# A graph network on one core: destinations' rows expanded by TensorE in edge order, attention gathering by permutation

## Chip, cores and metric

One Trainium2 chip, one core. The metric is device time of one execution in microseconds, median of several runs. Five engines work side by side: TensorE (PE), VectorE (DVE), ScalarE (ACT), GpSimd (POOL) and the SyncE queue (SP), which only issues DMAs.

## What is computed

A graph with 50,000 nodes of 64 values and 50,000 edges, sorted by destination. Cut to what matters:

```python
edge_index = stack([src, dst])                       # dst is sorted, src is not
h = maximum(layernorm(x), 0)
# first layer: three rounds of weighted neighbour sums
w = dinv[src] * edge_weight * dinv[dst]
y = h; acc = h / 4
for _ in range(3):
    y = segment_sum(y[src] * w[:, None], dst)
    acc = acc + y / 4
x = x + acc
h = maximum(layernorm(x), 0)
# second layer: attention of each source over its edges, then a GRU cell
feat = concatenate([h[src], edge_attr_16, h[dst]])    # 64 + 16 + 64
score = relu(feat @ W_att1.T + b_att1) @ W_att2.T + b_att2
alpha = softmax of score over the edges of one src
msg = segment_sum(alpha[:, None] * (h[dst] @ W_lin.T + b_lin), src)
out = x + where(src has edges, gru(h, msg), h)
```

## The kernel before, in words

A tile is 128 rows. There are NT = 392 node tiles and 392 edge tiles; `big` holds the nodes' rows, tile by tile.

**Prologue.** x is loaded into `big` and normed (`norm_all`, relus on ScalarE at L610), edge weights are summed to degrees on TensorE, and `dinv * h` is stored as table t_y0 (L1121, L404). Meanwhile the edge features and dst are put together in `edge_s` (L494) and stored as `t_edge` (L394), in edge order; VectorE waits for that store at L1049, as it reuses the place. `tables` counts the plans of the sweeps.

**Three sweeps** (class `Sweep`). GpSimd gathers the rows y[src] of an edge tile by an indirect DMA (L464), eight tiles to a chunk, into a ring of four chunks. VectorE writes weighted one-hots (`hots`, L1280) seven steps at a time: NQ = 112 batches of B = 7 steps per sweep, each step one (edge tile, node tile) pair. TensorE multiplies them (L841) and adds up destination tiles in PSUM; offsets and wait counts come from a table in `steps_t`. ScalarE scales the finished tiles (L636) and stores them as the next table (L639). During sweeps one and two VectorE also sorts the edges by source (`sort`, one piece in four of five batches); during sweep three `partial` (L1289 to L1293) adds up x, h and the first two sums into `big`, one group of eight tiles in every second batch, its operands loaded by SP (L425, L430).

**Second norm and edge rows**, after sweep three. VectorE adds the last sum (L1315), takes statistics (L1319), norms; ScalarE makes the relus (L663), VectorE the default output rows (L1328). SP stores per group of eight tiles x and h side by side into `t_xh`, h into `t_h2` and the default rows into out (L446 to L452). GpSimd meanwhile gathers all 392 tiles of edge rows from `t_edge` by the sorted permutation into `edge_s` (17 values per row), which also yields dst in source order.

**Attention**, in source order, NB = 56 batches of seven edge tiles. Per batch GpSimd gathers seven times x and h of the sources from `t_xh` (128 values) and seven times h of the destinations from `t_h2` (64 values), by lists that ScalarE stages (L668), and scatters seven output tiles (L468). `attention_step` is a pipeline over three batches: TensorE does `gru_products(s - 1)` (transposes L904, products with rhs_n L915) and then `layer_one(s + 1)` (transposes L883, per tile the products L895 with rhs1, L896 with the edge features' rhs_e and L897 with the bias row); ScalarE does `messages` (L680), tanh of the gates (L722), `features` (copies L691 to L696) and `factors` (L702, L705); VectorE scores, `evacuate` (L1413), maxima, running sums, new rows. At the end runs that cross partitions are mended by a tail of small operations.

Of the kernel before, what the change touches and what calls it, by code (L numbers as in the profile page):

```python
# [11 lines left out]
POOLE, ACTE, PEE = mybir.EngineType.Pool, mybir.EngineType.Activation, mybir.EngineType.PE  # L12
# [32 lines left out]
ROW = 20  # L45
# [6 lines left out]
def build(nc, x, src, dst, edge_attr, edge_weight, W_att1, b_att1, W_att2, b_att2, W_lin, b_lin,  # L52
          W_ih, b_ih, W_hh, b_hh, out):
    with ExitStack() as ctx:
# [25 lines left out]
        big = sb("big", [P, J * D])  # L80
        edge_s = sb("edge_s", [P, J * (ED + 1)])
# [4 lines left out]
        lst = sb("lst", [P, 2560])  # L86
        dst_r, dq_i, dq_f, ew_r, src_r = [lst[0:RT, k * 512:(k + 1) * 512] for k in range(5)]
        start_s, end_s = lst[:, 0:J], lst[:, J:2 * J]
        srcs_i, dsts_i, perm_i, scat_i = [lst[:, 2 * J + k * 406:2 * J + (k + 1) * 406].bitcast(I32) for k in range(4)]
# [8 lines left out]
        wst = sb("wst", [P, STEPS])  # L98
        iota_n = sb("iota_n", [P, P])
        node3 = sb("node3", [P, 3 * NT])  # L100
        dinv2, root, dlast = [node3[:, k * NT:(k + 1) * NT] for k in range(3)]
        rstd = sb("rstd", [P, NT])
        shift = sb("shift", [P, NT])
# [4 lines left out]
        dst_p = tl[:, 788:788 + J].bitcast(I32)  # L108
        y_two = sb("y_two", [P, 2 * GW])
        ring_w = edge_s[:, 4 * B * P:4 * B * P + IDLE + D]  # L110
        tail = edge_s[:, 4 * B * P + 4 * GW:4 * B * P + 6 * GW]
# [17 lines left out]
        st = [sb(f"st{h}", [P, 2 * B], I32) for h in range(2)]  # L129
        sst = [sb(f"sst{h}", [P, B], I32) for h in range(2)]  # L130
        ea7 = [work[:, 1792 + h * B * ED:1792 + (h + 1) * B * ED] for h in range(2)]
        eaT = [work[0:B * ED, 2016 + h * P:2016 + (h + 1) * P] for h in range(2)]
        ftS = [work[:, h * B * P:(h + 1) * B * P] for h in range(2)]
        q14 = [sb(f"q14_{h}", [P, 2 * B]) for h in range(2)]
        e14 = [sb(f"e14_{h}", [P, 2 * B]) for h in range(2)]
        score = [sb(f"score{h}", [P, B]) for h in range(2)]
        w_stage = sb("w_stage", [P, B * P])
# [10 lines left out]
        O2 = [carve(B * D) for h in range(2)]  # L148
# [5 lines left out]
        H2 = [scr[:, k * GW:(k + 1) * GW] for k in range(2)]  # L154
        OD = [scr[:, (2 + k) * GW:(3 + k) * GW] for k in range(2)]
        F = sb("F", [P, D + 1])
        q7 = [[sb(f"q7_{h}_{k}", [P, B]) for k in range(6)] for h in range(2)]
        st6 = [sb(f"st6_{h}", [P, B * 6]) for h in range(2)]
        row1 = sb("row1", [1, 3 * (P + 1)])
        row2 = sb("row2", [1, 2 * P])  # L160
        cT = sb("cT", [D + 1, P])
        co = sb("co", [D + 1, P + 1])
        fixr = sb("fixr", [P, D + 1])
        cbc = sb("cbc", [P, D + 1])
# [7 lines left out]
        XR = [w_stage[:, 0:GW], sb("xr1", [P, GW])]  # L172
        bcol = sb("bcol", [D, 1])
        rhs1 = sb("rhs1", [P, H1])
        rhs_e = sb("rhs_e", [B * ED, B * H1])
        w1e = sb("w1e", [ED, H1])
        b1row = sb("b1row", [1, H1])
# [23 lines left out]
        row_t = scr[0:1, 2 * NT + ROW * NQ + 2 * P:2 * NT + (ROW + 2) * NQ + 2 * P]  # L201
# [10 lines left out]
        ld_ea, ld_key, ld_w, ld_sorted, ld_dp = sem("ld_ea"), sem("ld_key"), sem("ld_w"), sem("ld_sorted"), sem("ld_dp")  # L212
        rows_ready, src_turned, src_listed = sem("rows_ready"), sem("src_turned"), sem("src_listed")
        sel_ready, sel_used, row_used, wst_ready = sem("sel_ready"), sem("sel_used"), sem("row_used"), sem("wst_ready")
        row_ready, ntc_ready, tops_ready, tops_used = sem("row_ready"), sem("ntc_ready"), sem("tops_ready"), sem("tops_used")
# [1319 lines left out]
```

## Time and profile before

| | |
|---|---|
| median of 3 runs | 4034.39 us (4033.27 to 4039.86) |
| profiled execution | 4040.38 us, its span 4038.5 us |
| busy: PE, DVE, ACT, POOL | 61%, 52%, 24%, 67% of the span |
| mean TensorE clock granted | 0.566 of 2.4 GHz |
| GpSimd's indirect DMAs | 1176 in the sweeps, 392 of edge rows, 784 + 392 in attention, 2 single |

Times of rows are microseconds from the span's start, means are nanoseconds. "idle before <- X" is how long an engine stood still ahead of an instruction and what ended that; a releaser "issue" is time in which it waited for nothing that the profile shows. DMA share is the mean busy share of the 16 DMA engines. Rows name tables without their number: t_y is any of the four, t_h is t_h2.

### The profile page before, as it was taken

The numbers are of one execution on the slowest core, as the hardware profiler recorded it, in microseconds if no ns is written. First come the engines' busy times: TensorE is split into PE (matmuls) and PEld (weight loads), VectorE is DVE, ScalarE is ACT, GpSimd is POOL, SyncE is SP. The second block draws the span as 40 slices with busy tenths as digits, with TensorE's granted clock in tenths as the row PEclk, the third lists the DMA queues.
The fourth block names the chain that finished last, engine by engine and source line by source line (L and its number), as shares of the span: only waits on it lengthen the run. The fifth ranks groups of instructions, "written<-read, shape, count | busy, mean of one in ns | idle before, by whom it ended". The sixth has DMA issues, their size and how long they took to land.

```text
span 4038.5 us, 49250 instructions
## 1 busy us (share of the span) xinstructions
PE 2460.5 (61%) x10329; PEld 1991.5 (49%) x10330; DVE 2089.8 (52%) x6848; ACT 965.8 (24%) x3441; POOL 2713.1 (67%) x2765
## 2 busy tenths in 40 slices
PE   2030777776777767777300001968877867887785
PEld 1020677775777757667300001646555645655563
DVE  7695655554555457767831100544554554555455
ACT  0191111111111111111035400322222232223222
POOL 0000777767777767777677777777777777777775
PEclk7555555555555555555555555676666676667666
DMA  9306222221222246667589801111111111111110
GB/s 156 47 1 132 47 52 52 52 49 42 54 50 52 57 79 131 138 132 142 126 169 210 178 7 19 32 33 31 31 31 32 31 31 32 32 31 31 32 31 17
DMA packets 725209, 265.60 MB, mean 66 GB/s; under 512 B 663654, under 2 KB 693149, under 8 KB 724929
## 3 DMA queue, kind: packets, MB, share of 16 engines
q1 hardware_dynamic: 484305, 136.69, 17.0%
q0 software_dynamic: 87872, 88.90, 9.7%
q10 hardware_dynamic: 152880, 38.54, 4.5%
q14 instruction: 125, 1.02, 0.1%
q8 instruction: 27, 0.44, 0.0%
HBM read 149.29 MB, written 119.27 MB: 66 GB/s over the span
## 4 chain that ended last, share of the span: by engine, by line
POOL 55%; issue 20%; PE 7%; DMA 5%; POOLq 1%; DVE 1%; ACT 1%; ACTq 0%; DVEq 0%
POOL edge_s L464 29%; POOL big L464 17%; POOL out_dram L468 9%; DMA edge_s<-t_y,srct_i 5%; PE psum L841 3%; PE psum L897 1%; PE psum L895 1%; PE psum L915 1%; PE psum L896 0%; PE psum L904 0%; POOLq L468 0%; PE psum L839 0%; POOLq L516 0%; DMA t_y<-y_two 0%; DVE edge_s L1280 0%
## 5 line engine op out<-in xcount | busy, mean ns | idle before, releaser
L464 POOL DMA_INDIRECT edge_s<-t_y,srct_i x1176 | 1165.0, 991 | 656.9 <-issue 589.4
L841 PE MATMUL psum<-edge_s 128*128 x4704 | 1089.8, 424 | 0.0
L841 PEld LDWEIGHTS psum<-edge_s 128*128 128x128 f32 x4704 | 1028.7, 330 | 16.1
L1280 DVE TENSOR_SCALAR edge_s<-iota_n,drel,wst 128x128 f32<-128x128 f32 x2352 | 644.1, 360 | 620.1 <-PE psum L843 614.2
L883 PE MATMUL psum<-ident,big 128*128 128x128 f32 x392 | 69.6, 330 | 772.5 <-DMA big<-t_h,st 772.5
L468 POOL DMA_INDIRECT out_dram<-scr,sst x392 | 401.6, 1025 | 138.6 <-issue 118.5
L464 POOL DMA_INDIRECT edge_s<-t_edge,lst x392 | 383.9, 979 | 148.7 <-issue 129.2
L464 POOL DMA_INDIRECT big<-t_xh,st x392 | 378.5, 966 | 125.2 <-issue 118.9
L464 POOL DMA_INDIRECT big<-t_h,st x392 | 374.7, 956 | 119.5 <-issue 117.9
L883 PEld LDWEIGHTS psum<-ident,big 128*128 128x128 f32 x392 | 53.2, 167 | 799.2 <-issue 786.6
L895 PE MATMUL psum<-rhs,work 128*128 128x144 f32 x784 | 307.9, 492 | 46.3 <-ACT work L696 46.3
L636 ACT ACTIVATE y_two<-psum,node 128x64 f32<-128x64 f32 x600 | 130.9, 329 | 773.4 <-PE psum L843 773.4
L839 PE MATMUL psum<-zeros_b 128*128 128x64 bf16 x336 | 78.0, 232 | 390.0 <-POOLq L526 238.7
L897 PE MATMUL psum<-b1row,ones 1*128 1x144 f32 x784 | 308.4, 491 | 0.0
L915 PE MATMUL psum<-rhs_n,big 128*128 128x320 f32 x784 | 301.9, 549 | 7.2 <-ACT big L683 3.1
L1413 DVE TENSOR_TENSOR big<-psum,bias_n 128x320 f32<-128x320 f32 x392 | 191.8, 491 | 200.6 <-PE psum L915 189.2
L636 ACT ACTIVATE edge_s<-psum,node 128x64 f32<-128x64 f32 x576 | 125.6, 329 | 613.2 <-PE psum L843 613.2
L839 PEld LDWEIGHTS psum<-zeros_b 128*128 128x128 bf16 x336 | 35.2, 105 | 459.3 <-issue 459.1
L1350 DVE SCALAR_TENSOR_TENSOR big<-psum,w2bc 128x144 f32<-128x144 f32 x392 | 100.9, 303 | 305.2 <-PE psum L897 278.4
L895 PEld LDWEIGHTS psum<-rhs,work 128*128 128x128 f32 x784 | 181.4, 288 | 149.0 <-issue 132.4
L896 PE MATMUL psum<-rhs_e,work 112*128 112x144 f32 x784 | 249.9, 418 | 0.0
L915 PEld LDWEIGHTS psum<-rhs_n,big 128*128 128x128 f32 x784 | 187.6, 248 | 114.0 <-issue 51.1
(325 smaller groups left out, 2953.5 us busy)
## 6 DMA issues: line engine op xcount, KB each, us to landing
work<-t_y SPq DMA_DIRECT2D x98, 256.0 KB
t_y<-y_two ACTq DMA_DIRECT2D x75, 256.0 KB, 2.6
edge_s<-t_y,srct_i POOLq DMA_INDIRECT x1176, 2.4
t_y<-edge_s ACTq DMA_DIRECT2D x72, 256.0 KB, 2.6
t_xh<-big SPq DMA_DIRECT2D x49, 256.0 KB, 4.6
t_xh<-scr SPq DMA_DIRECT2D x49, 256.0 KB, 4.3
t_h<-scr SPq DMA_DIRECT2D x49, 256.0 KB, 4.5
work<-in_x_dram SPq DMA_DIRECT2D x48, 256.0 KB
```

The costliest lines, as they stand in the source:

```text
L464: pool.indirect_dma_start(out=dst_ap, out_offset=None, in_=table, in_offset=bass.IndirectOffsetOnAxis(ap=idx, axis=0)).then_inc(s, 16)
L468: pool.indirect_dma_start(out=table, out_offset=bass.IndirectOffsetOnAxis(ap=idx, axis=0), in_=src_ap, in_offset=None, bounds_check=bound, ...
L636: S.activation(Y[m][:, i * D:(i + 1) * D], acc[:, (GC * m + i) * D:(GC * m + i + 1) * D], ACT.Copy, scale=scale[:, bass.ds(c, 1)]).then_in ...
L839: T.matmul(acc[:, bass.ds(off[2 * B], D)], zeros_b, zeros_b[:, 0:D], start=True, stop=False)
L841: T.matmul(acc[:, bass.ds(off[B + i], D)], hotf[m][:, i * P:(i + 1) * P], ring_w[:, bass.ds(off[i], D)], start=False, stop=False)
L883: mm = T.transpose(psT[i // 4][:, (i % 4) * P:(i % 4 + 1) * P], G4[k][:, i * 3 * D + D:(i + 1) * 3 * D], ident[:, :])
L895: T.matmul(o, ftS[h][:, i * P:(i + 1) * P], rhs1[:, :], start=True, stop=False)
L896: T.matmul(o, eaT[h][:, :], rhs_e[:, i * H1:(i + 1) * H1], start=False, stop=False)
L897: T.matmul(o, ones[0:1, :], b1row[:, :], start=False, stop=True).then_inc(at_h, 1)
L915: T.matmul(banks[i % 3][:, 0:5 * D], ftG[k % 2][:, i * P:(i + 1) * P], rhs_n[:, :], start=True, stop=True).then_inc(gr_m, 1)
L1280: v.tensor_scalar(hotf[m][:, i * P:(i + 1) * P], iota_n[:, :], drel[:, c:c + 1], wst[:, c:c + 1], ALU.is_equal, ALU.mult).then_inc(s.hot, 1)
L1413: v.tensor_tensor(gates[k % 2][:, i, :], banks[i % 3][:, 0:5 * D], bias_n[:, :], ALU.add).then_inc(gr_p, 1)
```

## The change

It is one kernel rewritten in several places.

- **Prologue.** `t_edge`, the load of the edge features and of dst in that layout, and VectorE's wait for the store are gone. The edge features are copied DRAM to DRAM into columns 64 to 79 of a new table `t_dst` (one row of 80 values per edge, in edge order) by SP after the sweeps' start. The destinations' numbers within their tiles are transposed on TensorE and stored as `t_rel`.
- **Sweep three.** `partial` runs in every batch; `second_norm` (add, statistics, and the norm by shifts and three Newton steps on VectorE, in four parts `LN2`) is laid into the last 50 batches; scale and shift are kept as columns 64 and 65 of `big`, whose rows are now 66 wide (`W2`), and stored with it as `t_xr` (`rows_store`).
- **After sweep three.** GpSimd gathers the sources' rows (66 values) from `t_xr` into `big` itself, group by group behind the default rows. TensorE expands the destinations: 112 batches of the same seven steps, one-hots turned (`turned_hots`, from a broadcast of `t_rel`), h2 chunks loaded back by SP (`for_batch`), results copied and stored into `t_dst` by ScalarE (`store_edges`). SP's and ScalarE's rows for the relus, h2 and the default output are interleaved with these.
- **Attention.** Per batch GpSimd gathers seven times 80 values from `t_dst` by the permutation and scatters seven tiles. The sources' h is made from `big` by seven relus on ScalarE in `features`; no lists are staged. The bias of layer one is a row of rhs_e (113 rows), the separate product is gone.

ScalarE in attention, before, around the tanh of the gates (L722): messages L680, copies of the GRU transposes, staging of the lists L668, then `features` of the next batch.

```order
L680 ACTIVATE big<-scr,q_1_2 128x64 [waits gr_den]
L680 ACTIVATE big<-scr,q_1_2 128x64 x6
L683 COPY big<-psum 128x512 [waits gr_t]
L685 COPY big<-psum 128x384 [waits gr_t]
L668 COPY st<-lst 128x7 [waits gr_o,at_g0]
L668 COPY st<-lst 128x7
L722 ACTIVATE big<-big 128x7x128 [waits gr_p]
L691 COPY work<-edge_s 128x112
L693 COPY work<-psum 128x512 [waits at_t]
```

The same place in the change; `space` holds the attention tiles now:

```order
L715 ACTIVATE space<-scr 128x64 [waits gr_den]
L715 ACTIVATE space<-scr 128x64 x6
L718 COPY space<-psum 128x512 [waits gr_t]
L720 COPY space<-psum 128x384 [waits gr_t]
L754 ACTIVATE space<-space 128x7x128 [waits gr_p]
L727 ACTIVATE space<-big 128x64 x7
L730 COPY work<-space 128x112 [waits at_g3]
L732 COPY work<-psum 128x512 [waits at_t]
```

The two staging copies are gone, and seven relus (L727) stand between the tanh and the copies of the next batch's transposes, which TensorE makes from what the relus write.

SP behind sweep three, before, for one group:

```order
L446 DMA t_xh<-big 128x8x64
L448 DMA t_xh<-scr 128x8x64 [waits n_h]
L449 DMA t_h<-scr 128x8x64
L452 DMA out_dram<-scr 128x8x64 [waits n_o]
```

and in the change, for one group with the expansion batch laid behind it:

```order
L479 DMA t_h<-work 128x8x64 [waits n_h]
L481 DMA out_dram<-work 128x8x64 [waits n_o]
L459 DMA space<-t_rel 128x896 [waits ex_hot]
L466 TENSOR_LOAD scr [waits ex_h0,ex_done]
L468 TENSOR_LOAD scr
L470 ISA
L470 DMA space<-t_h 128x8x64
```

Two stores per group are gone; a broadcast, two register loads and a load of h2 are there, and the load waits for the landing of the one before it.

GpSimd in attention, in the change, one batch (before, seven gathers each from t_xh and t_h2 stood ahead of the scatters):

```order
L503 DMA space<-t_dst,lst 128x80 x7
L507 DMA out_dram<-scr,lst 50000x64 [waits gr_o]
L507 DMA out_dram<-scr,lst 50000x64 x6
```

The gathers wait for nothing of their own; only the scatters wait for VectorE's new rows.

The diff, cut to its core:

```diff
@@ sync
-            sp.wait_ge(edge_ready, 1)
-            sp.dma_start(rows(t_edge), edge_s[:, :]).then_inc(edge_stored, 16)
...
+            for c in range(8):
+                sp.dma_start(t_dst[c * (E // 8):(c + 1) * (E // 8), D:WE],
+                             edge_attr[c * (E // 8):(c + 1) * (E // 8), :]).then_inc(ea_placed, 16)
...
+            def rows_store(c):
+                a, b = LN2[c] * GC, LN2[c + 1] * GC
+                sp.wait_ge(n_norm, c + 1)
+                sp.dma_start(tiled(t_xr, a, b), bigt[:, a:b, :]).then_inc(n_xs, 16)
...
+            def for_batch(q, m):
+
+                if q >= 4:
+                    sp.wait_ge(ex_hot, q - 3)
+                sp.dma_start(relb[m], rel_flat[q:q + 1, :].to_broadcast([P, B * P])).then_inc(ex_rel[m], 16)
+                if q >= 3:
+                    sp.wait_ge(ex_done, q - 2)
+                if q:
+                    sp.wait_ge(ex_h[(q - 1) % 4], 16 * ((q - 1) // 4 + 1))
...
+                sp.dma_start(ring_h[:, bass.ds(at_h2[0], GW)].rearrange("p (t f) -> p t f", f=D),
+                             t_h2[bass.ds(row[0], GC * P), :].rearrange("(t p) f -> p t f", p=P)).then_inc(ex_h[m], 16)
@@ gpsimd
-            for c in range(J):
-                gather(edge_s[:, c * (ED + 1):(c + 1) * (ED + 1)], t_edge, perm_i[:, c:c + 1], NP - 1, ed_g)
+            pool.wait_ge(n_xs, 16 * (len(LN2) - 1))
+            for g in range(NC):
+                pool.wait_ge(n_o, g + 1)
+                pool.sem_inc(order, 1)
+                for c in range(g * GC, (g + 1) * GC):
+                    gather(bigt[:, c, :], t_xr, srcs_i[:, c:c + 1], NP - 1, xs_g)
...
-                    gather(G4[k][:, c:c + 2 * D], t_xh, st[h][:, i:i + 1], NP - 1, at_g[h])
-                    gather(G4[k][:, c + 2 * D:c + 3 * D], t_h2, st[h][:, B + i:B + i + 1], NP - 1, at_g[h])
+                    gather(G4[b % 4][:, i * WG + D:(i + 1) * WG], t_dst[0:NP, :], perm_i[:, c:c + 1], NP - 1, at_g[b % 4])
@@ scalar
+            def store_edges(t):
+
+                m = t % 4
+                if t >= 4:
+                    act.wait_ge(ex_s[m], 16 * (t // 4))
...
+                act.wait_ge(ex_done, t + 1)
+                S.copy(EX[m], bank).then_inc(ex_out, 1)
+                act.wait_ge(ex_out, t + 4)
+                if t:
+                    act.wait_ge(ex_s[(t - 1) % 4], 16 * ((t - 1) // 4 + 1))
+                act.dma_start(dest.rearrange("(t p) f -> p t f", p=P), EX[m].rearrange("p (t f) -> p t f", f=D)).then_inc(ex_s[m], 16)
+
+            for g in range(ACT_LEAD):
+                relu(g)
+            for t in range(NQ + 1):
+                store_edges(t)
+                if t + ACT_LEAD < NC:
+                    relu(t + ACT_LEAD)
...
             def features(b, k):
 
                 h = k % 2
-                ea = at(edge_s, b, ED + 1).rearrange("p (j w) -> p j w", w=ED + 1)[:, :, 0:ED]
+                for i in range(B):
+                    xs = lambda first, w: big[:, bass.ds(b * (B * W2) + (i * W2 + first), w)]
+                    S.activation(G4[k][:, i * WG:i * WG + D], xs(0, D), ACT.Relu, bias=xs(D + 1, 1), scale=xs(D, 1)).then_inc(at_x, 1)
+                act.wait_ge(at_g[k], 4 * B * (b - k + 4))
+                ea = G4[k].rearrange("p (j w) -> p j w", w=WG)[:, :, 2 * D:WG]
@@ tensor
+                    pe.wait_ge(ex_hot, t + 1)
+                    pe.wait_ge(ex_h[m], 16 * u + 16)
+                    pe.wait_ge(ex_out, t + 1)
...
+                    for i in range(B):
+                        T.matmul(acc[:, bass.ds(off[i], D)], hotf[m][:, i * P:(i + 1) * P],
+                                 ring_h[:, bass.ds(off[B + i], D)], start=False, stop=False)
...
+                pe.wait_ge(at_x, 7 * b + 7)
...
-                    T.matmul(o, eaT[h][:, :], rhs_e[:, i * H1:(i + 1) * H1], start=False, stop=False)
-                    T.matmul(o, ones[0:1, :], b1row[:, :], start=False, stop=True).then_inc(at_h, 1)
+                    T.matmul(o, eaT[h][:, :], rhs_e[:, i * H1:(i + 1) * H1], start=False, stop=True).then_inc(at_h, 1)
@@ vector
-            dve.wait_ge(edge_stored, 16)
...
-                if b >= 2 * NQ + 10 and b % 2 and (b - 2 * NQ - 10) // 2 < NC:
-                    partial((b - 2 * NQ - 10) // 2)
+                if 0 <= b - 2 * NQ - 10 < NC:
+                    partial(b - 2 * NQ - 10)
+                while b >= 2 * NQ + 59 and normed[0] < NC and 2 * NQ + (NT + 7 + GC * normed[0]) // B + 5 <= b:
+                    second_norm(normed[0])
...
+                v.tensor_scalar(hotf[m][:, :], relb[m], node_of[:, 0:1], None, ALU.is_equal).then_inc(ex_hot, 1)
```

## Rows read from the trace of the kernel before

**Rows 1.** The page, part 4: shares of the chain of work that ended last, by engine.

```profile
POOL 55%; issue 20%; PE 7%; DMA 5%; POOLq 1%; DVE 1%; ACT 1%; ACTq 0%; DVEq 0%
```

**Rows 2.** Windows by stage: us, busy by engine, then TensorE clock, DMA share, GB/s.

```profile
904.00:1425.00 521.00, 392.40 (x1826) 363.64 (x1826) 266.64 (x931) 85.47 (x393) 383.36 (x392) 0.50 0.23 51
1425.00:1966.00 541.00, 393.18 (x1825) 364.04 (x1826) 367.97 (x1083) 87.19 (x400) 395.72 (x392) 0.50 0.61 124
1966.00:2487.00 521.00, 0.33 (x4) 0.17 (x3) 112.97 (x427) 137.26 (x401) 384.80 (x393) 0.50 0.61 126
2507.00:4038.50 1531.50, 1208.82 (x3986) 855.19 (x3986) 769.48 (x2776) 436.98 (x1459) 1141.63 (x1162) 0.65 0.12 31
```

**Rows 3.** The page, part 5: indirect transfers, rhs_n products (busy us, mean ns | idle before).

```profile
L468 POOL DMA_INDIRECT out_dram<-scr,sst x392 | 401.6, 1025 | 138.6 <-issue 118.5
L464 POOL DMA_INDIRECT edge_s<-t_edge,lst x392 | 383.9, 979 | 148.7 <-issue 129.2
L464 POOL DMA_INDIRECT big<-t_xh,st x392 | 378.5, 966 | 125.2 <-issue 118.9
...
L915 PE MATMUL psum<-rhs_n,big 128*128 128x320 f32 x784 | 301.9, 549 | 7.2 <-ACT big L683 3.1
```

**Rows 4.** Timeline of one attention batch, TensorE and ScalarE: start us, us, engine, line.

```profile
3050.61 1.75 PE L883 MATMUL psum<-ident,big 128*128 128x128 f32 x7 [11.22 <-DMA big<-t_h,st]
...
3056.68 0.84 PE L897 MATMUL psum<-b1row,ones 1*128 1x144 f32 x2
3057.45 0.85 PE L895 MATMUL psum<-rhs,work 128*128 128x144 f32 x2
...
3069.41 4.97 PE L915 MATMUL psum<-rhs_n,big 128*128 128x320 f32 x14
3077.53 0.65 PE L883 MATMUL psum<-ident,big 128*128 128x128 f32 x4 [3.15 <-DMA big<-t_h,st]
...
3074.94 0.95 ACT L722 ACTIVATE big<-big 128x896 f32<-128x896 f32 x1 [4.86 <-DVE big L1413]
```

**Rows 5.** Timeline of the prologue: SP's queue, VectorE, GpSimd.

```profile
75.62 40.38 SPq L389 DMA_DIRECT2D edge_s<-in_edge_attr_dram  x3
...
132.98 0.57 DVE L1049 CAST edge_s<-drel 128x784 bf16<-128x784 f32 x1 [24.28 <-DMA t_edge<-edge_s]
...
392.45 1.31 POOL L464 DMA_INDIRECT edge_s<-t_y,srct_i  x1 [262.07 <-issue]
```

**Rows 6.** Timeline of VectorE in sweep three: first and last of partial's four, next one-hots.

```profile
1609.90 0.68 DVE L1289 TENSOR_TENSOR work<-work 128x512 f32<-128x512 f32 x1
...
1612.07 0.69 DVE L1293 TENSOR_TENSOR big<-big,work 128x512 f32<-128x512 f32 x1
1612.91 1.88 DVE L1280 TENSOR_SCALAR edge_s<-iota_n,drel,wst 128x128 f32<-128x128 f32 x7 [0.15 <-DVE big L1293]
```

**Rows 7.** Windows, a stretch of the second norm with full DMA.

```profile
2100.00:2200.00 100.00, 0.00 (x0) 0.00 (x0) 13.18 (x19) 53.24 (x155) 73.92 (x75) 0.50 1.00 209
```

**Rows 8.** Timeline of TensorE, two batches of sweep three behind one another.

```profile
1601.16 3.24 PE L841 MATMUL psum<-edge_s 128*128 x14
...
1604.76 3.24 PE L841 MATMUL psum<-edge_s 128*128 x14
```

**Rows 9.** DMA issues by line: size of one, median us from issue to landing.

```profile
t_h<-scr SPq DMA_DIRECT2D x49, 256.0 KB, 4.5
...
xr<-t_y SPq DMA_DIRECT2D x24, 256.0 KB, 2.8
```

**Rows 10.** Timeline of ScalarE, relus of two groups of the second norm.

```profile
2203.99 2.76 ACT L663 ACTIVATE scr<-big,shift,rstd 128x64 f32<-128x64 f32 x8 [2.10 <-DMA out_dram<-scr]
...
2209.07 2.76 ACT L663 ACTIVATE scr<-big,shift,rstd 128x64 f32<-128x64 f32 x8 [2.32 <-DMA out_dram<-scr]
```

**Rows 11.** Windows of 3 us in the batch of rows 4 and right after it.

```profile
3069.00:3072.00 3.00, 2.96 (x8) 1.82 (x7) 0.76 (x2) 1.02 (x4) 2.39 (x3) 0.61 0.16 43
...
3078.00:3081.00 3.00, 2.19 (x10) 1.50 (x8) 0.72 (x4) 2.58 (x10) 2.39 (x3) 0.53 0.06 16
```

More of the change, by code:

```diff
@@ L44 @@
 COUNTED = "counts and offsets of the staircase, bounded by the numbers of tiles"
-ROW = 20
+ROW = 23
+NOTHING = 6 * 512
+W2 = D + 2
+WE = D + ED
+WG = 2 * D + ED
+DUMMY = NP
+LN2 = (0, 13, 26, 39, NC)
+EX_LAG = 6
+ACT_LEAD = 10
 EXP_MIN = -200.0
@@ L292, in tiles @@
             spot[0] += count * width
-            return [big[:, first + k * width:first + (k + 1) * width] for k in range(count)]
-        G4 = tiles(4, 3 * D * B)
+            return [space[:, first + k * width:first + (k + 1) * width] for k in range(count)]
+        G4 = tiles(4, WG * B)
         ftG = tiles(2, B * P)
         gates = [g.rearrange("p (i w) -> p i w", w=5 * D) for g in tiles(2, B * 5 * D)]
-        hh = [[t[:, i * H1:(i + 1) * H1] for i in range(B)] for t in tiles(2, B * H1)]
-        XH = tiles(2, B * P)
-        fix_in, fix_cat, fix_out = tiles(1, P)[0], tiles(1, P)[0], tiles(1, D)[0]
+        hh = tiles(B, H1)
+        fix_in, fix_cat, fix_out = tiles(1, W2)[0], tiles(1, P)[0], tiles(1, D)[0]
         banks = [psE, ps[7], psC]
@@ L430, in _, with y4_load @@
                 sp.dma_start(part[0][k][:, 0:(b - a) * D].rearrange("p (t f) -> p t f", f=D), tiled(x, a, b)).then_inc(ld_p[k], 16)
-            for g in range(NC):
+            def y4_load(g):
                 k, m = g % 2, g % 4
@@ new lines, in _ @@
+            rel_flat = t_rel.rearrange("(q i) e -> q (i e)", i=B)
+            for i in range(NC + 2):
+                k = i % 2
+                if i < NC:
+                    a, b = i * GC, min((i + 1) * GC, TFULL)
+                    sp.wait_ge(n_h, GC * (i + 1))
+                    sp.dma_start(tiled(t_h2, a, a + GC), rows_of(H2[k])).then_inc(n_hs[k], 16)
+                    sp.wait_ge(n_o, i + 1)
+                    sp.dma_start(tiled(out, a, b), rows_of(OD[k][:, 0:(b - a) * D])).then_inc(n_os[k], 16)
+                    if b == TFULL:
+                        sp.dma_start(out[TFULL * P:N, :], OD[k][0:TREST, (b - a) * D:(b - a + 1) * D]).then_inc(n_os[k], 16)
+                else:
+                    sp.wait_ge(n_hs[k], 16 * (24 + int(k == 0)))
+                q = i - EX_LAG
+                if q == 0:
+                    sp.wait_ge(SW[2].done, NQ)
+                    sp.dma_start(ring[:, 0:GW].rearrange("p (t f) -> p t f", f=D), tiled(t_h2, 0, GC)).then_inc(ex_h0, 16)
+                if q >= 0:
+                    for_batch(q, q % 4)
@@ L456, in _ @@
+            for q in range(NC + 2 - EX_LAG, NQ):
+                for_batch(q, q % 4)
             for h in range(2):
                 sp.wait_ge(at_s[h], 16 * B * IT)
-            sp.wait_ge(fix_stored[3], 16)
+                sp.wait_ge(n_os[h], 16 * (24 + 2 * int(h == 0)))
+            sp.wait_ge(fix_stored, 16)
         @block.gpsimd
```

458 lines of the change are left out of this document (242 added, 216 removed).

## Prediction, written before the changed kernel ran

> **What bounds the kernel now.** I read the chain of waits first [rows 1]: it is GpSimd's, its indirect transfers and the gaps in which it issues them. The windows [rows 2] cut the span into stages: sweep two 521 us, sweep three 541 us, 521 us of 392 edge-row gathers with the second norm beside them, and, after 20 us in which the first gathers land, attention, 1531.5 us; the clock column has TensorE at 1.2 GHz (0.50) in all of them but attention (0.65). In attention a gather costs GpSimd 0.97 us and a scatter 1.03 us, with about 0.3 us of gap each [rows 3]; 14 x 1.26 + 7 x 1.33 = 26.95 us per batch, and the timeline [rows 4] has a batch every 26.92 us (3050.61 to 3077.53), TensorE idle 3.15 us of it for the last gather. A gather of 17 values costs it what one of 128 does (979 and 966 ns [rows 3]), so what counts is how many there are.
>
> **Prologue.** The edge table and VectorE's wait for its store go: 24.3 us on the way to the first gather at 392.45 [rows 5]. Nothing else is waited for as long there. I take -24. Some 25 small operations before the first one-hots cost VectorE about 8 us, but GpSimd has four chunks of its ring to fill then: 0.
>
> **Sweeps.** The edge features now go into t_dst by DRAM-to-DRAM DMAs in sweep one, 50,000 pieces of 64 bytes on SP's queue. The nearest row is the load of the same pieces, 40.4 us for SP [rows 5]. GpSimd waits only for the chunk before the last, so the cost lies between 0 and 40 us; I take 3. In sweep three partial() comes every batch instead of every second. VectorE then has 1.9 us of one-hots and 3.0 us of partial (four operations of 0.69 to 0.73 us [rows 6]) in a batch of 541/112 = 4.8 us; its three loads plus the rest also fill the DMA engines (they add about 3.9 us per group at 209 GB/s [rows 7]). Some 49 batches at about 5.2 us are 20 us late, of which the ring absorbs part; afterwards TensorE can catch up, as it does a batch in 3.6 us [rows 8]. With the second norm spread over the last 50 batches (0.7 + 1.1 us per group, and less DMA than before) I take +12, bounds -10 and +50.
>
> **Between the sweeps and attention** is now 540.7 us (1966.2 to the first transposes at 2506.9). New, in order:
> - Norm tail and row store. The last y group is stored, loaded (twice 2.8 us [rows 9]), added, measured and normed in 20 small operations, about 15 us as an estimate; then 80 tiles of 264 bytes per row, 2.7 MB, are 13 us at 209 GB/s on SP's queue ahead of h2: about 26 us until the first h2 store. GpSimd starts at about 30.
> - GpSimd: 392 gathers of source rows at 1.33 us (75 per 100 us under full DMA [rows 7]) end at 551; with its restart 566. That is the floor of the stage.
> - TensorE's expansion: 112 batches, no less than 3.6 us each [rows 8], 403 us. But every batch also needs 256 KB of h2 loaded and 256 KB of t_dst stored, and 224 KB of broadcast destinations. 256 KB takes 1.25 us at 209 GB/s; the broadcast has no row: nothing at best, 1.25 us at worst, I take 0.7, since its pieces are the largest. SP holds the next h2 load until the last has landed, ScalarE the next store likewise; landing takes 2.8 us in a quieter stretch and 4.5 in a full one [rows 9].
> - While h2 and default rows are stored too (43 batches; the six groups ahead take 24 us) a group moves four transfers of 256 KB, the broadcast and five gathers: 5.0 + 0.7 + 0.7 = 6.4 us of DMA; before, a group with four transfers took 5.1 [rows 10]. With SP's queue in order I take 6.8: 292 us. The other 69: landing 2.8, two register loads, issue and the other queue's share, between 3.6 (TensorE) and 6.8: 4.3, 297 us.
> - Drain and restart: last store 5, fix gather and seven gathers with their landing 13.
>
> Sum 26 + 24 + 292 + 297 + 18 = 657: **+116**. The floor gives +25; 6.8 us for all 112 gives +289. The Trainium skill, "DMA: Bandwidth & Descriptors", section "Specifications", asks for at least 512 bytes per piece for the full rate; all but the broadcast here have 256 or fewer. The trace agrees: 209 GB/s is all that a DMA share of 1.00 gives [rows 7]. By the HBM limit of 358 GB/s on the same page a group would take 4 us and the sum would be about 110 us lower.
>
> **Attention.** GpSimd's 21 transfers become 14: 7 x 1.26 + 7 x 1.33 = 18.1 us per batch. What ends last then is the ring through the engines, which nothing hides any more: transposes of the next batch, layer-one products and, beside them, running sums and messages, the products of rhs_n, evacuation, tanh of the gates, and now, new in this ring, seven relus of source rows that ScalarE issues after that tanh and whose end the next transposes await. From [rows 4]: transposes at 3050.61, tanh ends at 3075.89, 25.3 us. The seven one-row bias products go: 0.77 us each from its start to the next column, -5.4. Seven relus with scale and bias add 2.4 (eight take 2.76 [rows 10]), semaphores 0.1: 22.4. In this batch the rhs_n products took 4.97 us; over all 56 the mean is 301.9/56 = 5.4 [rows 3], 0.4 more: **22.8 us**. It saves 4.1 x 56 = 230 of 1531.5; the first batch also waits for 7 gathers instead of 14, which is counted above. Bounds: 18.1 (GpSimd) gives -493, no saving but that of the 3.15 us of idle less the relus gives -40.
>
> **Sum.** -24 + 15 + 116 - 230 = -123 on the profiled execution's 4040.4 us (span 4038.5): 3917. That execution lies 6 us over the median of the runs; I forecast **3912**.
>
> **Rivals.**
> 1. *The clock rises in layer one.* TensorE has 1.2 GHz through the sweeps and the layer-one products, though busy without a pause, and 2.4 only from within the wide rhs_n products on (0.61 granted at 3069 to 3072 [rows 11]); after a pause of 3 us it is down again, and the new ring pauses for 4. Every third product of layer one, the one-row bias, goes; whether what is left raises the clock, or keeps it up, no row shows. The ring then shrinks toward GpSimd's 18.1 us: up to -263 more, about 3690. The Trainium skill, "TensorE: Matmul & The Clock Gate", section "Part 1: The HAM clock gate", has it that sustained activity releases the throttle. By that rule layer one should run at 2.4 GHz; here 14 us of it do not raise it, which keeps this at 0.2.
> 2. *Expansion hides behind GpSimd.* If landing stays near 2.8 us and the broadcast is free, the stage is 566 and the time 3821. For: half of the batches run without the h2 and default stores. Against: full DMA in the first half. 0.15.
> 3. *Slower than before: the serial expansion.* SP loads one h2 chunk per batch and waits for each; ScalarE does so with stores, in rows of 320 bytes that no row here prices. From 6.8 us upward for all 112 batches it costs 173 us more: 4085. It turns slower than before at about 6.1 us per late batch. 0.13.
>
> That the change does not do what it says (fewer transfers) is excluded by the order: the count falls by 392.
>
> **Chances.** Forecast 0.5, rivals 0.2, 0.15, 0.13, the rest to mixtures. About 0.2% is what a measurement of this kernel can tell from no change. Slower 0.13, within 0.2% 0.02, faster 0.85. The range takes in rival 1 almost whole, rival 2, and upward an expansion of 6 us per late batch: 3690 to 4040.
>
> **What would show it.** First gather near 368. Sweep three at 550 to 560. Expansion batches 6 to 7 us apart while t_h2 is stored, then 4 to 5, DMA share near 1.0 in the first part; source gathers done before the last t_dst store. In attention a batch every 22 to 24 us, GpSimd waiting for VectorE's output, relus right ahead of the transposes, clock at 0.5 in layer one. Wrong if attention batches come every 18 to 20 us, if the expansion's batches are under 3.8 or over 6 us after the stores end, or if sweep three exceeds 590.

## The result, and the profile after

The changed kernel takes 4269.45 us (median of 4 runs, 4265.08 to 4272.05) where the kernel before takes 4037.12 beside it: ratio 1.0572, 95% interval 1.0552 to 1.0592. It is 232 us slower; 123 us faster was forecast. Its profiled execution has a span of 4269.5 us, so the stages can be set against those of before, each taken from the same instruction to the same instruction (first product of sweep one, end of the last batch of sweep three, first transposes of attention, end of the span; before: 404.6, 1966.3, 2506.9 and 4038.5). The last column is a kernel of the experiments, c1, which is the change with one number altered.

| change against before, us | forecast | after | c1 |
|---|---|---|---|
| up to the first product | -24 | -20.5 | -20.3 |
| three sweeps (1561.7 before) | +15 | +428.5 | +64.3 |
| to the first transposes (540.6) | +116 | +217.6 | +117.2 |
| attention (1531.6) | -230 | -394.6 | -393.1 |
| sum | -123 | +231.0 | -231.9 |

The windows of the changed kernel ("after") by stage answer [rows 2]. They give us, busy time of PE, PEld (the loading of weights into TensorE), DVE, ACT and POOL, then clock, DMA share, GB/s:

```profile
384.00:1045.00 661.00, 390.64 (x1818) 362.62 (x1818) 290.32 (x994) 85.63 (x392) 385.53 (x389) 0.50 0.29 44
1045.00:1710.00 665.00, 391.69 (x1826) 364.20 (x1826) 265.26 (x926) 85.53 (x392) 384.62 (x393) 0.50 0.21 42
1710.00:2374.00 664.00, 386.00 (x1792) 357.71 (x1793) 443.46 (x1474) 83.76 (x384) 389.42 (x383) 0.50 0.69 129
2374.00:3132.50 758.50, 386.43 (x1797) 358.05 (x1796) 115.92 (x194) 205.26 (x521) 391.86 (x402) 0.50 0.77 168
3132.50:4269.50 1137.00, 746.65 (x3202) 606.92 (x3202) 760.18 (x2777) 547.69 (x1677) 774.48 (x777) 0.77 0.10 22
```

Sweep two has 1826 products and 392 gathers as before, busy for the same 392 and 385 us, and yet lasts 665 us instead of 521. Nobody works longer; everybody waits longer. All three sweeps have nearly the same length, though the work of VectorE and of the DMA engines beside them differs, so that work is not the cause. The page's chain by engine has turned from GpSimd [rows 1] to TensorE:

```profile
PE 40%; DVE 17%; issue 16%; ACT 7%; DMA 6%; POOL 2%; SPq 1%; ACTq 1%; DVEq 0%; POOLq 0%
```

The timeline of TensorE in sweep two of after shows how; a batch begins with the one product of L869:

```profile
1188.88 0.23 PE L869 MATMUL psum<-zeros_b 128*128 128x64 bf16 x1 [2.85 <-DVE space L1346]
1189.03 3.25 PE L871 MATMUL psum<-space 128*128 x14
...
1195.11 0.23 PE L869 MATMUL psum<-zeros_b 128*128 128x64 bf16 x1 [2.78 <-DVE space L1346]
...
1201.36 0.23 PE L869 MATMUL psum<-zeros_b 128*128 128x64 bf16 x1 [2.81 <-DVE space L1346]
...
1205.50 0.26 PE L869 MATMUL psum<-zeros_b 128*128 128x64 bf16 x1
```

Three gaps of 2.8 us and one batch without, then the same again: 6.25 us, 6.25, 6.25, 4. The releaser named is VectorE's one-hots, but VectorE is itself idle then: in this stretch it starts them at 1198.59 after 4.16 us of waiting for TensorE, and has ended them 0.9 us before TensorE starts. Where the engine named had long been done, it is another cause. What happens at the head of each batch, and differently in one of four, is the loading of the batch's offsets into TensorE's registers (L862, L864), which is not counted as work. The line of the change that touches it is not in the diff's core above, because I left it out there: the steps' table got three more columns.

```diff
-ROW = 20
+ROW = 23
```

A row of the table is now 92 bytes instead of 80, and only every fourth row begins at a multiple of 16 bytes.

In attention a batch takes 20.2 us (transposes of batch 8 to those of batch 50, divided by 42; 27.0 before by the same count), and GpSimd's rows read as forecast, 14 transfers of 0.98 to 1.01 us [rows 3]:

```profile
L503 POOL DMA_INDIRECT space<-t_dst,lst x392 | 385.7, 984 | 119.5 <-issue 119.5
...
L966 PE MATMUL psum<-rhs_n,space 128*128 128x320 f32 x784 | 253.9, 478 | 64.1 <-DVE space L1519 45.3
```

### The profile page after: what moved, and what is told of

It is laid out like the page before. It is cut to its first block, busy times and chain, and to the rows that moved or that the text cites. A ratio compares the mean times of both kernels' runs of the same rounds, so it can differ in the third digit from the quotient of the medians.

```text
span 4269.5 us, 55065 instructions
## 1 busy us (share of the span) xinstructions
PE 2384.2 (56%) x11346; PEld 2103.3 (49%) x11347; DVE 2171.0 (51%) x7049; ACT 1144.0 (27%) x3773; POOL 2343.4 (55%) x2372
## 4 chain that ended last, share of the span: by engine, by line
PE 40%; DVE 17%; issue 16%; ACT 7%; DMA 6%; POOL 2%; SPq 1%; ACTq 1%; DVEq 0%; POOLq 0%
PE psum L871 21%; DVE space L1346 11%; PE psum L919 6%; PE psum L966 5%; DMA space<-t_rel 3%; POOL space L503 2%; ACT space L727 2%; PE psum L935 2%; DVE scr L1505 2%; DMA space<-t_y 2%; PE psum L869 1%; ACT space L715 1%; PE psum L947 1%; DVE scr L1496 1%; PE psum L948 1%
## 5 line engine op out<-in xcount | busy, mean ns | idle before, releaser
L503 POOL DMA_INDIRECT space<-t_y,srct_i x1176 | 1172.2, 997 | 1049.0 <-DMA t_y<-space 354.5
L1346 DVE TENSOR_SCALAR space<-iota_n,drel,space 128x128 f32<-128x128 f32 x2352 | 644.1, 361 | 902.1 <-PE psum L873 898.7
L871 PE MATMUL psum<-space 128*128 x4704 | 1090.0, 424 | 0.0
L871 PEld LDWEIGHTS psum<-space 128*128 128x128 f32 x4704 | 1029.3, 330 | 15.5
L651 ACT ACTIVATE space<-psum,space 128x64 f32<-128x64 f32 x1176 | 256.7, 330 | 1819.2 <-PE psum L873 1819.2
L869 PE MATMUL psum<-zeros_b 128*128 128x64 bf16 x336 | 78.3, 233 | 823.9 <-DVE space L1346 562.4
L507 POOL DMA_INDIRECT out_dram<-scr,lst x392 | 395.5, 1009 | 232.2 <-issue 129.4
L503 POOL DMA_INDIRECT big<-t_xr,lst x392 | 383.2, 978 | 220.4 <-issue 131.7
L869 PEld LDWEIGHTS psum<-zeros_b 128*128 128x128 bf16 x336 | 35.5, 106 | 891.7 <-issue 891.7
L503 POOL DMA_INDIRECT space<-t_dst,lst x392 | 385.7, 984 | 119.5 <-issue 119.5
L919 PE MATMUL psum<-space 128*128 x1568 | 363.4, 425 | 0.0
L919 PEld LDWEIGHTS psum<-space 128*128 128x128 f32 x1568 | 342.9, 330 | 4.9
L966 PE MATMUL psum<-rhs_n,space 128*128 128x320 f32 x784 | 253.9, 478 | 64.1 <-DVE space L1519 45.3
L948 PE MATMUL psum<-rhs_e,work 113*128 113x144 f32 x784 | 230.6, 389 | 0.0
```

Source lines behind the costliest of these rows:

```text
L503: pool.indirect_dma_start(out=dst_ap, out_offset=None, in_=table, in_offset=bass.IndirectOffsetOnAxis(ap=idx, axis=0)).then_inc(s, 16)
L507: pool.indirect_dma_start(out=table, out_offset=bass.IndirectOffsetOnAxis(ap=idx, axis=0), in_=src_ap, in_offset=None, bounds_check=bound, ...
L651: S.activation(Y[m][:, i * D:(i + 1) * D], acc[:, (GC * m + i) * D:(GC * m + i + 1) * D], ACT.Copy, scale=scale[:, bass.ds(c, 1)]).then_in ...
L869: T.matmul(acc[:, bass.ds(off[2 * B], D)], zeros_b, zeros_b[:, 0:D], start=True, stop=False)
L871: T.matmul(acc[:, bass.ds(off[B + i], D)], hotf[m][:, i * P:(i + 1) * P], ring_w[:, bass.ds(off[i], D)], start=False, stop=False)
L919: T.matmul(acc[:, bass.ds(off[i], D)], hotf[m][:, i * P:(i + 1) * P], ring_h[:, bass.ds(off[B + i], D)], start=False, stop=False)
```

## Experiments

### The width of a table's row: c1, b1, b2, b3, b5

**c1**, the change with rows of 24 words (the table moved down by 168 words to find the room):

```diff
-ROW = 23
+ROW = 24
```

> The changed kernel, the rows of the steps' table padded from 23 to 24 words (a multiple of 16 bytes), nothing else. Theory A (a register load of TensorE from an address that is no multiple of 16 bytes costs some 2.4 us; with 92-byte rows three batches of four have such addresses): sweeps one and two fall from 662 and 665 us to about 521 each, sweep three to 541-560, late expansion batches from 5.8 to 4-4.3 us; time 3720-3860. Rival B (the sweeps are slow because the one-hots, the ring and the scaled rows now lie in another tile, or through the copy of edge features or the other added DMAs): sweeps stay at 660, time 4250-4290.

Measured: 3799.04 us, 0.9404 of before (0.9388 to 0.9420), 470 us less than the change. Windows of c1:

```profile
384.00:903.00 519.00, 390.48 (x1818) 362.21 (x1818) 289.21 (x994) 85.87 (x392) 382.73 (x389) 0.50 0.37 56
903.00:1425.00 522.00, 392.51 (x1826) 363.91 (x1826) 264.22 (x926) 85.77 (x392) 383.20 (x392) 0.50 0.28 54
1425.00:2010.50 585.50, 386.15 (x1793) 357.70 (x1793) 435.93 (x1448) 84.19 (x385) 393.16 (x383) 0.50 0.80 145
2010.50:2668.00 657.50, 386.08 (x1794) 357.83 (x1794) 121.48 (x221) 203.44 (x521) 394.11 (x402) 0.50 0.93 195
```

Sweeps one and two are as before. The expansion, which loads from the same table, gains too: its last 66 batches take 4.54 us on average instead of 5.77. Rival B is out. Two numbers missed what was expected of c1: sweep three (585 us, not 541 to 560) and the late expansion batches (not 4 to 4.3 us); c4 and c5 below deal with them.

**b1**, the kernel before with rows of 23 words:

> The kernel before, its table's rows widened from 20 to 23 words, nothing else of it changed. Theory A: each sweep goes from 521-541 to about 660 us, every fourth batch short, time 4400-4460. Rival B: no change, 4035.

Measured: 4447.29 us, ratio 1.1014 (1.0990 to 1.1039); sweeps of 660, 665 and 646 us. Three words of padding that nothing reads cost this kernel 410 us. (To find the room, the table also moved down, by 392 words here and in b2. It moved in c1 too, which is fast, and b1 and b2 have it at the same place and differ in cost, so the place is not what costs.)

**b2**, the same with `ROW = 22`:

> The kernel before with rows of 22 words (88 bytes: every second row at a multiple of 16, the others of 8). A with a 16-byte rule: every second batch is 2.4 us late, mean 5.1 us, 575 us per sweep, time about 4190-4200. A with an 8-byte rule: no change, 4035. Rival B: 4035.

Measured: 4257.22 us, ratio 1.0539 (1.0521 to 1.0557). TensorE's timeline of b2 in sweep two alternates, as the 16-byte rule wants; 8 bytes are not enough:

```profile
1021.91 0.23 PE L839 MATMUL psum<-zeros_b 128*128 128x64 bf16 x1 [0.55 <-DVE edge_s L1280]
...
1028.16 0.23 PE L839 MATMUL psum<-zeros_b 128*128 128x64 bf16 x1 [2.80 <-DVE edge_s L1280]
...
1031.76 0.23 PE L839 MATMUL psum<-zeros_b 128*128 128x64 bf16 x1 [0.16 <-issue]
...
1038.01 0.23 PE L839 MATMUL psum<-zeros_b 128*128 128x64 bf16 x1 [2.80 <-DVE edge_s L1280]
```

Batches of 6.25 and 3.6 us: the load off the boundary costs 2.65 us. The whole, 4257 us, is above the 4190 to 4200 expected. The sweeps took 597, 601 and 583 us, a little over my 575, as not every short batch is as short as 3.6 us.

**b3**, the kernel before with rows of 20 words, the two wait counts one word further on:

```diff
-steps_t[0:1, bass.ds(ROW * t + 16, 2)]
+steps_t[0:1, bass.ds(ROW * t + 17, 2)]
```

> The kernel before with rows of 20 words, the two wait counts at words 17 and 18 in place of 16 and 17: in every batch the load of two words is off a multiple of 16 bytes, the load of sixteen is not. If each of the two loads has half of the 2.4 us: a batch needs 4.8 us against GpSimd's 4.4-4.65, time 4050-4110. If the load of two words has all of it: 6.0 us, 670 us per sweep, 4480. If only the load of sixteen has it, or rival B holds: 4035.

Measured: 4037.45 us, ratio 0.9993 (0.9981 to 1.0005). A load of two words off the boundary costs nothing that shows here.

**b5**, b2 with its load of sixteen as two loads of eight:

```diff
-_, off = load(steps_t[0:1, bass.ds(ROW * t, 16)])
+off = load(steps_t[0:1, bass.ds(ROW * t, 8)]) + load(steps_t[0:1, bass.ds(ROW * t + 8, 8)])
```

(`load` stands for the call in full.)

> b2 (the kernel before with 88-byte rows) with its load of sixteen words as two loads of eight at the same alignment. If an unaligned load costs by the word (0.17 us each): as b2, 4257, every second batch at 6.25 us. If by the load: 5.4 us per second batch, 4550-4900. If only a long load costs, above eight words: 4035-4060.

Measured: 4337.44 us, ratio 1.0719 (1.0701 to 1.0737), which is none of the three: 80 us over b2. The timeline has batches of 6.52 and 3.84 us in turn: both kinds grew by a quarter of a microsecond (the three sweeps together by 76 us, 0.23 for each of 336 batches), the price of one more load, while the part that comes from the boundary stayed where it was, 2.68 us. So that part seems to go by the number of words (2.65 us for sixteen, 0.17 each), not by the load; by this two words would cost an estimated 0.33 us, which the slack of b3's batches would hide. That is inferred from two sizes; loads of one and of four words were not measured.

### The one-row product: c2, c3, c6, b6

**c3**, c1 with the product of before added again, now with zeros:

```diff
+T.matmul(o, ones[0:1, :], zrow, start=False, stop=True)     # zrow is 1 x 144
```

> c1 with a third product per tile in layer one again, one row of ones by a row of zeros, as the bias product of before. Theory C (the clock rose in layer one because the one-row products went): layer one is at 1.2 GHz again, the granted clock of attention falls from 0.76 toward 0.65 and a batch needs 25-28 us, time 4080-4200. Rival D (the clock rose because the batch is shorter and has less idle in it; the one-row products only cost their own time, 0.24 us each at 2.4 GHz, 0.77 at 1.2): clock stays at 0.74-0.77, batch 22-23 us, time 3890-3950.

Measured: 4250.93 us, ratio 1.0528 (1.0510 to 1.0545); batch 27.9 us. The product costs 452 us, even more than C said, and rival D is out. C has the clock right: in c3 it is at 1.2 GHz through layer one in all 56 batches, in c1 it rises within layer one. But that is the smaller part of the price. Windows of c1 (in layer one of a batch; right behind that; in layer one of a later batch), then of c3, both in layer one:

```profile
3320.00:3323.00 3.00, 3.00 (x14) 3.00 (x14) 2.69 (x10) 1.10 (x5) 0.00 (x0) 0.50 0.00 0
3323.00:3326.00 3.00, 2.65 (x17) 2.05 (x16) 2.85 (x18) 1.66 (x5) 0.76 (x1) 0.97 0.00 0
3357.00:3360.00 3.00, 2.42 (x18) 2.21 (x17) 2.70 (x10) 0.86 (x4) 2.20 (x3) 0.95 0.17 34
```

```profile
3320.00:3323.00 3.00, 3.00 (x10) 2.01 (x9) 2.69 (x10) 1.27 (x6) 0.00 (x0) 0.50 0.00 0
3326.00:3331.00 5.00, 5.00 (x17) 3.59 (x15) 1.58 (x12) 0.00 (x0) 3.78 (x5) 0.50 0.08 21
```

In the first window of each both have a clock of 0.50, 1.2 GHz, but in the same 3 us c1 gets 14 products done and c3 ten. The third line of c1 is layer one of a later batch, with the clock already up for its last products. The timelines of TensorE and its weight loads tell why, c1 first, then c3:

```profile
3318.09 0.58 PEld L947 LDWEIGHTS psum<-rhs,work 128*128 128x128 f32 x2
3318.33 0.69 PE L947 MATMUL psum<-rhs,work 128*128 128x144 f32 x2
3318.57 0.58 PEld L948 LDWEIGHTS psum<-rhs_e,work 113*128 113x128 f32 x2
3318.81 0.69 PE L948 MATMUL psum<-rhs_e,work 113*128 113x144 f32 x2
```

```profile
3327.18 0.50 PEld L950 LDWEIGHTS psum<-rhs,work 128*128 128x128 f32 x2 [0.28 <-issue]
3327.19 0.85 PE L950 MATMUL psum<-rhs,work 128*128 128x144 f32 x2
3327.59 0.58 PEld L951 LDWEIGHTS psum<-rhs_e,work 113*128 113x128 f32 x2
3327.83 0.69 PE L951 MATMUL psum<-rhs_e,work 113*128 113x144 f32 x2
3328.44 0.50 PEld L952 LDWEIGHTS psum<-scr,ones 1*128 1x128 f32 x2 [0.28 <-issue]
3328.45 0.84 PE L952 MATMUL psum<-scr,ones 1*128 1x144 f32 x2
3329.22 0.50 PEld L950 LDWEIGHTS psum<-rhs,work 128*128 128x128 f32 x2 [0.28 <-DVE space L1461]
```

In c1 weights start loading 0.24 us ahead of their product, beside the one before. In c3 the weights of the one-row product, and those of the product behind it, start only with their own product: steps of 0.64, 0.62 and 0.77 us in place of 0.48. A tile takes 2.03 us instead of 0.96 at the same clock. From the first product of layer one to the transposes behind it c3 needs 14.23 us in each batch and c1 6.6 (mean of batches 8 to 49). Seven tiles at 0.96 are 6.7 already. In c1 the risen clock ends layer one sooner, after 6.0 us on average, but TensorE then waits 0.6 us for ScalarE's messages (L715), so nearly the whole gain here is the spacing of the products.

**c6**, c3 with `ones[:, :]` and 128 rows of zeros:

> c3 with the added product of 128 rows of zeros in place of one row: as many products and columns in layer one as in c3. Theory C1 (it is the one-row contraction, a product that uses one row of the array, that holds layer one at 1.2 GHz): the clock is as in c1 (0.76 in attention), the added products cost 7 x 0.24-0.3 us: batch 21.5-22.5 us, time 3865-3925. Theory C2 (a third product per tile does it, whatever its rows): as c3, batch 27.9 us, time 4240-4260.

Measured: 3824.99 us, ratio 0.9449 (0.9431 to 0.9468); batch 20.85 us, layer one 7.9. As many products and columns, but every one with full rows, and 426 us are back. C2 is out. C1 has the clock right (0.77 in attention, as in c1, against 0.62 in c3), but its time was at least 40 us too high: layer one is 1.85 us longer than in c1, as said, and the batch only 0.6, as the wait for ScalarE's messages is gone and every fourth batch, a long one in both, is shorter here (23.8 us against 24.9). The clock rises in layer one:

```profile
3320.00:3323.00 3.00, 3.00 (x13) 3.00 (x14) 2.43 (x10) 2.07 (x8) 1.81 (x2) 0.50 0.21 40
3324.00:3327.00 3.00, 3.00 (x24) 3.00 (x23) 2.76 (x7) 1.78 (x7) 0.00 (x0) 0.89 0.00 0
```

The Trainium skill, "TensorE: Matmul & The Clock Gate", Part 2, section "Step-by-step: what each phase is for", has it that a weight load's time goes by its columns and that the count of rows does not matter. For the time of one load the trace of c3 agrees (mean 308 ns with one row, 311 and 337 with 128 and 113). For the sequence of loads and products the rows do matter here: 2.03 us per tile against c6's 1.44 at the same clock.

**b6**, the kernel before with its bias product widened to 128 rows, the bias in row 0, its 21 transfers per batch kept:

> The kernel before, its seven one-row bias products per batch turned into products of 128 rows (the bias in row 0, zeros below), still 21 transfers of GpSimd per batch. If the batch of before is GpSimd's (as the prediction read it), layer one shrinks from 14.2 to 7-8 us and the time stays: batch 26.4 us, 4020-4040. If the one-row products set it already, the batch falls toward 21-24 us and the time to 3750-3950.

Measured: 4024.64 us, ratio 0.9968 (0.9958 to 0.9978). Layer one fell from 13.1 to 7.4 us on average, and a batch still took 26.9 us: GpSimd's. So the attention batch stands in four kernels at 27.0 (before), 26.9 (b6: one-row products gone), 27.9 (c3: seven transfers gone, seven relus put in) and 20.2 us (c1: both gone). Neither part of the change gains anything without the other.

**c2**, c1 with the relus of the source rows ahead of the tanh:

```diff
 messages(s - 1, kb)
+source_rows(s + 1, (k + 1) % 4)      # the seven relus, taken out of features
 act.wait_ge(gr_p, 7 * s + 7)
 S.activation(rz, rz, ACT.Tanh, scale=0.5)
```

> c1 with the seven relus of the source rows moved on ScalarE ahead of its tanh of the gates, into the time in which it waits for VectorE's evacuation. If the attention batch (20.3 us in c1) is the ring with the relus in it, as the prediction said, it loses up to 2.4 us of it and meets GpSimd's 18.1: 18.1-18.6 us, attention 100-120 us shorter, time 3680-3705. Rival (GpSimd or the products set the 20.3 us): no change, 3799.

Measured: 3713.58 us, ratio 0.9192 (0.9177 to 0.9208), 85 us less than c1, a little short of the 100 to 120 expected; batch 18.3 us, at GpSimd's floor of 18.1. The relus were in the ring.

### The stores of rows: c4, c5, and the sum: c7, c8

Sweep three of c1 is still 67 us over before. Its timelines, SP's queue first, then VectorE, show one of three such stalls (30.2, 34.7 and 30.3 us):

```profile
1870.75 0.57 SPq L445 DMA_DIRECT2D t_xr<-big  x1
1873.85 35.93 SPq L440 DMA_DIRECT2D space<-t_y  x1
```

```profile
1916.74 0.69 DVE L1374 TENSOR_TENSOR big<-big,space 128x512 f32<-128x512 f32 x1 [34.72 <-DMA space<-t_y]
```

A quarter of the source rows (3432 KB in pieces of 264 bytes) is stored; the load of the last sum stands behind it on SP's queue, and VectorE waits for that with the next one-hots queued behind the wait.

**c4**, c1 with that store cut into groups, one behind each load:

```diff
-def rows_store(c): ... sp.dma_start(tiled(t_xr, a, b), bigt[:, a:b, :])      # 4 stores
+def rows_store(): g = rows_due.pop(0) ...                                    # 49 stores
```

> c1 with the store of the source rows cut into 49 groups, one behind each load of the last sum, in place of four parts of up to 104 tiles. Theory E (sweep three is late because VectorE's add waits up to 35 us for a load queued behind 3.4 MB of rows on SP's queue): the two stalls of 29-38 us go, sweep three falls from 585 to 535-560 us, time 3740-3775. Rival F (the DMA engines are full of 264-byte pieces whatever the order): the stalls spread, sweep three stays within 10 us, time 3790-3805.

Measured: 3754.86 us, ratio 0.9304 (0.9289 to 0.9319); sweep three 525.8 us against 517.5 before. Theory E holds; the sweep is even below its 535 to 560. Of the 59 us gained there 6 are lost again up to attention: the first expansion batch now comes 76 us after the sweep instead of 67.

**c5**, c1 with `t_h2` by partition, `"(t p) f -> p t f"` turned into `"(p t) f -> p (t f)"` in its stores and loads:

> c1 with t_h2 kept by partition: pieces of 2048 bytes in place of 256 in its 49 stores and 113 loads, nothing else. Theory G (the expansion's batches are set by the landing of h2 loads in 256-byte pieces): late batches fall from 4.46 to 3.6-4.0 us, early ones from 6.0 to 4.8-5.6, time 3710-3765. Rival H (bytes or the serial waits set it, not pieces): late batches stay at 4.3-4.5, time 3785-3800.

Measured: 3742.62 us, ratio 0.9262 (0.9246 to 0.9277). Early batches fell from 6.02 to 5.25 us, late ones from 4.54 to 4.17; an h2 load lands in 2.9 us in place of 4.0 (median). Theory G holds in the time and the early batches; the late ones lie between its 3.6 to 4.0 us and the 4.3 to 4.5 of H, so their landing is not all that sets them.

**c7**, c1 with the edits of c2, c4 and c5:

> c1 with the three edits of c2, c4 and c5 together. If they add up (-85.5, -44.2 and -56.4 us against c1 at 3799.0): 3613. If they share a limit (GpSimd's 392 gathers of source rows, which set a floor of the stage between, or its 18.1 us per attention batch): up to 3640.

Measured: 3600.19 us, ratio 0.8899 (0.8884 to 0.8914). They add up, with 13 us to spare.

**c8**, c7 with the tables of source rows and of the last sum by partition too:

> c7 with the source rows' table and the last sum's table kept by partition too (pieces of 2112 and 2048 bytes in place of 264 and 256; the lists of sources are turned to that order by five operations of VectorE). The 67 to 76 us from the end of sweep three to the first expansion batch hold the store of ten groups in 264-byte pieces; at 200 GB/s it takes 13 us in place of some 25: 10-25 us less than c7, 3590-3605. If GpSimd's 392 gathers set the stage, or the pieces' size does not matter there: within 5 us of c7.

Measured: 3577.41 us, ratio 0.8836 (0.8818 to 0.8853). The gap from sweep three to the first expansion batch went from 70.0 to 45.4 us. This is the fastest version, 692 us under the change as made. Its attention batch of 18.3 us is at GpSimd's floor. The chain of the whole span and TensorE's wait for a gather ahead of a batch's transposes fit this:

```profile
POOL 36%; issue 21%; DMA 16%; DVE 10%; PE 9%; ACT 3%; SPq 2%; ACTq 1%; DVEq 1%; POOLq 1%
```

```profile
3315.76 1.75 PE L956 MATMUL psum<-ident,space 128*128 128x128 f32 x7 [5.10 <-DMA space<-t_dst,lst]
```

## Why the prediction was wrong

**Prologue, -24: right.** The first gather is issued at 367.47 us instead of 392.45, the first product of the sweeps comes 20.5 us earlier.

**Sweeps, +15: the step that failed, +428.** I had costed what the change adds to VectorE, SP and the DMA engines in the sweeps and took TensorE's batch of 3.6 us [rows 8] over unchanged. None of the terms or rivals had the table's row width in it, as I had read a constant as bookkeeping. By c1 against after, the width costs 364 us in the sweeps and 100 in the expansion, 463 of the span; b1 puts nearly the same on the kernel before (+410, its three sweeps alone). Without it the change is what was forecast in sign: 3799 us, inside the range, and that in part by luck: the miss left in the sweeps (+64 for +15) and the one in attention (-393 for -230) pull opposite ways.

Within the sweeps c1 leaves +64. The copy of the edge features (+3) is in fact free: sweep one took 519 us. Sweep three was said to take 550 to 560 us and wrong above 590; c1 has 585 against 517.5 by the count used here, which is 609 by the one used there: +67 where +12 was forecast. Partial in every batch was sized rightly (c4 leaves +8); what I had overlooked is the wait behind another transfer in SP's queue. I had looked at the last row store alone, as a stretch of time, and not at what stands queued behind the three before it.

**Between, +116: after +218, c1 +117.** In c1 the terms came as 67 us to the first expansion batch (26 + 24 said), 6.02 us for each of the first 44 batches (6.8), 4.54 for the others (4.3), 22 for drain and restart (18). The sum hit because a miss of +17 and one of -27 nearly cancel with the rest. The first is the row store: 2640 KB landed in 28.6 us, 94 GB/s where I had taken the 209 of [rows 7]. Pieces of 264 bytes at a distance of 264 did not move as fast as those of 256: in c4 only such stores are under way from 1960 to 1990 us, and they get 99 to 103 GB/s. The Trainium skill, "DMA: Bandwidth & Descriptors", section "How a descriptor splits into AXI transactions", says that a piece is split into transactions of 256 bytes plus one for what is left over, and that for a piece which does not start at a multiple of 256 bytes the bytes from the boundary below it are fetched too. The trace agrees in direction, but no run here kept 264-byte pieces and moved their starts.

**Attention, -230: wrong in size, -394.** The ring was the right picture: with the one-row product in place (c3) its terms give 25.3 + 2.4 + 0.1 = 27.8 us, measured 27.9. The mis-sized term is the bias product: 0.77 us from its start to the next was said, -5.4 per batch. With its slower neighbours it is 1.09: from the first product of layer one to the transposes behind it the time went from 14.23 to 6.6, -7.6. That is 2.2 us more. The clock, kept as it was in the sum, gives 1.8 more behind layer one: 0.46 from the GRU transposes to the rhs_n products, and 1.4 in these (4.04 instead of 5.42). That makes 18.8 us, where three batches of four take 18.6 on average (17.8 to 19.0); the fourth takes 24.5 to 25.7, for a mean of 20.2. In this one VectorE stands still twice in its scores, here in c1:

```profile
3302.31 0.31 DVE L1456 SCALAR_TENSOR_TENSOR space<-psum,w2bc 128x144 f32<-128x144 f32 x1 [2.77 <-issue]
3304.72 0.31 DVE L1456 SCALAR_TENSOR_TENSOR space<-psum,w2bc 128x144 f32<-128x144 f32 x1 [2.10 <-issue]
```

It falls on every fourth batch, and the attention loop turns every fourth. In the trace of c1 each of these 22 gaps (two in each of 11 long batches) has a packet of 8 KB on the DMA queue of instructions in it, 0.1 to 0.9 us behind its start (3300.4 and 3302.8 us for the two above). So VectorE seems to wait for its own instructions there; no run tested it.

**Rival 1** named the clock in layer one, up to -263 (3649 us in full; it says about 3690). It came about in part. In c1 the clock rose within layer one in nearly every batch, and the mean clock of attention is 0.77 against 0.65 before. What it gave is less than was said, 1.8 us per batch, as within layer one the wait for ScalarE's messages takes most of it back. The 1.2 GHz of the kernel before was read from one batch [rows 4]; in 9 of its 56 batches layer one ran at 2.4 GHz in 7.96 us, one-row products and all, in one of them with this window:

```profile
2971.50:2979.50 8.00, 7.96 (x43) 5.94 (x44) 6.93 (x29) 4.13 (x17) 6.17 (x7) 1.00 0.06 16
```

**Rival 2** (expansion hidden behind GpSimd) did not come about: 657 us in c1 is far over the floor of 566. **Rival 3**, the one on the slower side, had its price per late batch too high, 4.54 in c1; where the change did run slower, at 5.77, this still was under its turning point of 6.1. So the slower result came by none of the ways named.

## What to carry to other kernels

Keep each row of a table that TensorE loads into registers, many words at a time, at a multiple of 16 bytes, and treat a changed stride or constant in a diff as a change to every loop that reads by it. Avoid a product of one row among full ones in a loop that TensorE bounds: make the bias a row of an operand that is there already, or fill it up with zeros (426 us between c3 and c6). When a ring of waits and another engine's floor are both near the time, take one away alone and nothing happens, so experiments on one part must be read together with those on the other.

## What the runs showed of the hardware that was not expected

- A register load of sixteen words by TensorE from an address off a multiple of 16 bytes took 2.65 us longer (b2: batches of 6.25 and 3.6 us in turn); 8 bytes off (b2) and 4, 8 and 12 bytes off (b1) gave batches of 6.25 to 6.3 us alike. One load more, of eight words, costs about 0.24 us (b5). Loads of two words off the boundary left the time unchanged (b3).
- Weights of a product behind or at a one-row product were not loaded ahead of it: 2.03 us per tile of three fp32 products with one of a single row (c3), 1.44 with three full ones (c6), both at 1.2 GHz.
- With the one-row products in c3 the clock stayed at 0.50 through 14.3 us of layer one without a pause, in all 56 batches; with full rows in their place (c6) it rose within layer one. In the kernel before, 9 of 56 batches came into layer one with the clock up and kept 1.00 through it, one-row products included.
- The store of 264-byte pieces ran at 83 to 94 GB/s in c1 (3432 KB in a median of 42.3 us, 2640 KB in 28.6) and, with nothing beside it, at 99 to 103 in c4, where 256-byte pieces reached 209 [rows 7].
- h2 loads of 256 KB landed in 4.0 us in pieces of 256 bytes and in 2.9 in pieces of 2048, though other traffic in 256-byte pieces went on beside them (c5).
